# Graph network kernel: first edges found by products on TensorE, four buffers for h, lower halves made by GpSimd

**Profiler page.** How to read it: one execution, slowest core, us unless ns; L and a number is a source line. 1 busy time by engine, 2 the same in 40 slices (tenths; PEclk the granted TensorE clock), 3 DMA queues, 4 the chain that set the end, 5 groups by cost and what they waited for, 6 DMA issues and landing times.

```text
span 2307.1 us, 45500 instructions
## 1 busy us (share of the span) xinstructions
PE 1950.1 (85%) x13622; PEld 1734.2 (75%) x13623; DVE 1680.1 (73%) x2576; ACT 1716.5 (74%) x6085; POOL 1649.2 (71%) x1729
## 2 busy tenths in 40 slices
PE   1025998998998998998998998998989989989987
PEld 1003888887887887887887888887888888878887
DVE  7627677778778777777777776777787787786773
ACT  7415786887877877877878868878878878778782
POOL 6477777777777777777777777777777777777720
PEclk7557899999999999999999999999999999999998
DMA  8574544554545545544554544555545545455420
GB/s 269 184 250 154 162 161 158 163 161 161 177 150 163 178 150 162 174 155 157 173 160 154 172 158 152 172 160 155 169 159 163 162 160 172 152 157 176 150 85 8
DMA packets 135259, 372.45 MB, mean 161 GB/s; under 512 B 33948, under 2 KB 70236, under 8 KB 125260
## 3 DMA queue, kind: packets, MB, share of 16 engines
q0 software_dynamic: 92272, 329.69, 44.6%
q1 hardware_dynamic: 35822, 35.57, 5.0%
q10 hardware_dynamic: 7120, 6.71, 1.0%
HBM read 388.83 MB, written 12.85 MB: 174 GB/s over the span
## 4 chain that ended last, share of the span: by engine, by line
POOL 51%; issue 21%; ACT 9%; PE 8%; DVE 6%; DMA 5%; DVEq 0%; POOLq 0%; ACTq 0%
POOL rows L437 48%; PE pB L696 5%; ACT xneg L543 4%; DMA xblk<-in_edge,bnow 3%; POOL xblk L426 3%; ACT xown L557 2%; PE pF L696 1%; DVE part L1110 1%; PE acc L696 1%; DVE hot L1087 1%; ACT Wih L521 1%; DMA hsplit<-W1h 1%; DVE xblk L1105 1%; ACT zT L620 0%; DVE part L1101 0%
## 5 line engine op out<-in xcount | busy, mean ns | idle before, releaser
L437 POOL DMA_INDIRECT rows<-hsplit,sidxT x1563 | 1486.9, 951 | 503.1 <-issue 460.9
L543 ACT ACTIVATE xneg<-xblk,neg 128x96 f32<-128x96 f32 x2940 | 840.8, 467 | 316.4 <-DMA xblk<-in_edge,bnow 294.2
L696 PEld LDWEIGHTS pB<-h1T,Wih 128*128 128x128 f32 x4704 | 592.8, 207 | 41.4 <-issue 30.4
L696 PE MATMUL pB<-h1T,Wih 128*128 128x128 f32 x4704 | 602.4, 291 | 17.4 <-issue 14.5
L696 PE MATMUL acc<-rows,hot 128*128 x1764 | 426.4, 388 | 71.4 <-DMA rows<-hsplit,sidxT 70.9
L557 ACT ACTIVATE xown<-xblk,mask 128x96 f32<-128x96 f32 x1470 | 409.1, 462 | 0.0
L696 PEld LDWEIGHTS acc<-rows,hot 128*128 128x128 f16 x1764 | 241.2, 138 | 198.0 <-issue 90.6
L1101 DVE TENSOR_REDUCE part<-xneg 128x96 f32<-128x2880 f32 x98 | 308.9, 3152 | 89.7 <-ACT xneg L543 78.9
L696 PE MATMUL pB<-featT,W1e 96*128 96x128 f32 x2352 | 281.4, 277 | 0.2 <-ACT featT L488 0.2
L696 PEld LDWEIGHTS pB<-featT,W1e 96*128 96x128 f32 x2352 | 276.6, 193 | 5.3 <-ACT featT L488 0.4
L589 ACT ACTIVATE gio<-pB,gb 128x128 f32<-128x128 f32 x588 | 171.1, 361 | 141.8 <-PE pB L696 141.4
(11 more groups left out here) (186 smaller groups left out, 1861.3 us busy)
## 6 DMA issues: line engine op xcount, KB each, us to landing
rows<-hsplit,sidxT POOLq DMA_INDIRECT x1563, 2.8
xa<-in_x SPq DMA_DIRECT2D x49, 128.0 KB, 2.7
xf<-in_x SPq DMA_DIRECT2D x49, 128.0 KB
out<-ob SPq DMA_DIRECT2D x49, 128.0 KB
rows<-in_x SPq DMA_DIRECT2D x6, 896.0 KB, 8.9
hsplit<-W1h ACTq DMA_DIRECT2D x4, 896.0 KB, 4.3
Wih<-in_wih SPq DMA_DIRECT2D x3, 1024.0 KB, 8.9
hsplit<-W ACTq DMA_DIRECT2D x3, 896.0 KB, 4.4
```

The costliest lines, as they stand in the source:

```text
L437: pool.indirect_dma_start(rows[:, (u * GR + j) % RC, :], None, hsplit, bass.IndirectOffsetOnAxis(ap=sidxT[:, u * GR + j:u * GR + j + 1], a ...
L543: last = nc.scalar.activation(xnegT[:, :, k], xblk[r][:, k, :], ACT.Identity, bias=neg[:, r, k:k + 1])
L696: return nc.tensor.matmul(o, l, r, start=a, stop=b)
```

**Starting point.**

| | before |
|---|---|
| median of 3 runs | 2309.41 us (2304.87 to 2311.64) |
| profiled execution | 2308.8 us, span 2307.1 us |
| busy share PE, PEld, DVE, ACT, POOL | 85%, 75%, 73%, 74%, 71% |
| first row gather starts | 116.09 us |
| table of first edges ready | about 111.5 us |
| last slice pair, 2200 to 2307 us | PE 90.6 us busy, POOL 6.1 us |

**Computes.**

```python
h = maximum(layernorm(x), 0)
agg = segment_sum(h[src], dst)                       # layer 0
h = relu(agg @ W_rel + b_rel + h @ W_root)
i, f, g, o = split(h @ W_ih.T + b_ih + b_hh)
x = x + (sigmoid(o) * tanh(sigmoid(i) * tanh(g))) @ W_fc + b_fc
h = maximum(layernorm(x), 0)                         # layer 1
out1 = segment_sum(edge, dst); out2 = segment_max(edge, dst); out3 = out1 / maximum(count, 1)
x = x + relu(concat([h, out1, out2, out3, u]) @ W1 + b1) @ W2 + b2 + h
```

**Modification.** The gathers of blocks of 400 edges and ScalarE's coarse counts are gone. Each transposed block b of 128 chunks (128 edges each) gives, on VectorE, a matrix of 128 chunks x 768 nodes that is one where a node lies after the last destination of the chunk before and not after the last of its own chunk. TensorE multiplies it with the chunk's 128 destinations and its number, which selects for each node the chunk in which its edges begin; VectorE counts in these 128 values (128x128, from PSUM). h's halves have four buffers and not two, and GpSimd makes the lower halves, before its first row gather. The statistics of layer norm are handed to ScalarE in four steps (groups 0-1, 2-3, 4-5, 6) and not in two (0-3, 4-6). A branch for other inputs, not entered here, is widened.

```diff
-SB = 400
-NB = E // SB
+BT = 6
+REP = 2048
...
+        prev = sb("prev", [P, 13], f32)
+        endr = sb("endr", [P, 13], f32)
+        bbase = sb("bbase", [P, 13], f32)
...
         hs = [group(W1h[:, :, :].rearrange("p k m -> p (k m)"), 0, f16),
-              group(W2[:, :, :].rearrange("p k m -> p (k m)"), 0, f16)]
+              group(W2[:, :, :].rearrange("p k m -> p (k m)"), 0, f16),
+              group(W1e[:, :, :].rearrange("p k m -> p (k m)"), 0, f16),
+              group(x0f, 0, f16)]
...
-        raw = [w[:, 0:(NCB - 1) * P].rearrange("p (b c) -> p b c", c=P) for w in (x1f, xownf)]
-        raw_tail = [xownf[0:TAIL, 2000 + k * P:2000 + (k + 1) * P] for k in range(2)]
+        rawS = x1f[:, 0:(NCB - 1) * P].rearrange("p (b c) -> p b c", c=P)
+        rawS_tail = xownf[0:TAIL, 2000:2000 + P]
+        rawD = xownf[:, 0:NCB * (P + 1)].rearrange("p (b c) -> p b c", c=P + 1)
+        raw = [rawS, rawD[:, 0:NCB - 1, 0:P]]
+        raw_tail = [rawS_tail, rawD[0:TAIL, NCB - 1, 0:P]]
...
+        colB = x0f[:, 2048:2048 + BT * P]
+        uniq = [giof[:, q * BT * P:(q + 1) * BT * P] for q in range(2)]
+        junk = [zTf[:, q * P:(q + 1) * P] for q in range(8)]
...
+        found = [[b[:, q * (P + 1):(q + 1) * (P + 1)] for q in range(3)] for b in (acc[:, :], pE[:, :], pBf[0], pBf[1])]
+        FB = len(found)
...
+        def blocks_of(t):
+
+            return [b for b in range(NCB) if 4 * b - 1 <= t <= 4 * b + 4]
+
+        def tiles_of(b):
+
+            return [t for t in range(NT) if b in blocks_of(t)]
+
+        def last_of(t):
+
+            return t % 3 == 2 or t == NT - 1
+
+        def h_written(eng):
+
+            for q in range(len(hs)):
+                eng.wait_ge(h_out[q], 16 * len(range(q, NG, len(hs))))
...
-            sp.dma_start(erow_i, dst[0:E].rearrange("(b s) -> s b", s=SB)[SB - 1:SB, :],
+            ends = dst.rearrange("(k p) -> k p", p=P)[:, P - 1:P]
+            by_chunk = ends[0:(NCB - 1) * P, :].rearrange("(b c) o -> c (b o)", c=P)
+            sp.dma_start(prev[1:P, 0:NCB - 1].bitcast(i32), by_chunk[0:P - 1, :],
+                         allow_slow_non_contiguous=True).then_inc(l_e, 16)
+            sp.dma_start(prev[0:1, 1:NCB].bitcast(i32), by_chunk[P - 1:P, :],
+                         allow_slow_non_contiguous=True).then_inc(l_e, 16)
+            sp.dma_start(prev[1:TAIL, NCB - 1:NCB].bitcast(i32), ends[(NCB - 1) * P:NCH - 1, :],
                          allow_slow_non_contiguous=True).then_inc(l_e, 16)
...
+            const(nc.gpsimd.iota(rawD[:, :, P:P + 1], [[P, NCB], [0, 1]], 0, 1, allow_small_or_imprecise_dtypes=True))
+            const(nc.gpsimd.iota(bbase[:, :], [[4 * P, NCB]], -P, 0, allow_small_or_imprecise_dtypes=True))
+            const(nc.gpsimd.iota(colB, [[1, BT * P]], 0, 0, allow_small_or_imprecise_dtypes=True))
+            const(nc.gpsimd.memset(prev[0:1, 0:1].bitcast(i32), -1))
+            pool.wait_ge(consts, 10)
...
-            drows = dst[0:E].rearrange("(b s) -> b s", s=SB)
-            for t in range(NT):
-                pool.wait_ge(coarse_ready, t + 1)
-                if t >= SLOTS:
-                    pool.wait_ge(fine_used, t - SLOTS + 1)
-                pool.indirect_dma_start(fine[t % SLOTS], None, drows,
-                                        bass.IndirectOffsetOnAxis(ap=blku[:, t:t + 1], axis=0),
-                                        bounds_check=NB - 1, oob_is_err=False).then_inc(fine_in[t % SLOTS], 16)
-
-            for q in range(2):
-                pool.wait_ge(h_out[q], 16 * ((NG + 1 - q) // 2))
+            for g in range(NG):
+                pool.wait_ge(ln_h, g + 1)
+                nc.gpsimd.tensor_tensor(hs[g % len(hs)][:, :, D:2 * D], hg[g % 3], hs[g % len(hs)][:, :, 0:D],
+                                        ALU.subtract).then_inc(ln_split, 1)
+
+            h_written(pool)
             pool.wait_ge(sidx_ready, 1)
...
                 if first(f):
                     pool.wait_ge(bidx, 2)
+                    pool.wait_ge(zeroed, 2)
...
-            act.wait_ge(nodeh_ready, 1)
-            act.wait_ge(ends_ready, 1)
-            ends = pTA[:, :, :].rearrange("p a n -> p (a n)")[:, 0:NB]
-            for t in range(NT):
-                if t >= 3:
-                    act.wait_ge(coarse_done, t - 2)
-                last = nc.scalar.activation(cjunk[t % 3], ends, ACT.Sign, bias=nodeh[:, t:t + 1], scale=-1.0,
-                                            accum_out=blk[:, t:t + 1])
-                last.then_inc(coarse_done, 1)
-
             def write_h(g):
                 act.wait_ge(ln_split, g + 1)
                 act.dma_start(hsplit[g * LNG * P:(g + 1) * LNG * P, :].rearrange("(t p) d -> p t d", p=P),
-                              hs[g % 2]).then_inc(h_out[g % 2], 16)
+                              hs[g % len(hs)]).then_inc(h_out[g % len(hs)], 16)
 
 
             for g in range(NG):
                 act.wait_ge(ln_stats, g + 1)
-                if g >= 2:
-                    act.wait_ge(h_out[g % 2], 16 * (g // 2))
+                if g >= len(hs):
+                    act.wait_ge(h_out[g % len(hs)], 16 * (g // len(hs)))
                 if g >= 3:
                     act.wait_ge(ln_split, g - 2)
...
-                copy(hs[g % 2][:, :, 0:D], hg[g % 3]).then_inc(ln_h, 1)
+                copy(hs[g % len(hs)][:, :, 0:D], hg[g % 3]).then_inc(ln_h, 1)
...
-            pe.wait_ge(consts, 10)
-            pe.wait_ge(erow_ready, 1)
-            pTf = pTA[:, :, :].rearrange("p a n -> p (a n)")
-            mm(pTf[:, 0:NB], ones1, erow, True, True).then_inc(ends_ready, 1)
-
+            pe.wait_ge(consts, 13)
...
+            pe.wait_ge(sidx_ready, 1)
+            for b in range(NCB):
+                pe.wait_ge(uniq_ready, b + 1)
+                rows_b = P if b < NCB - 1 else TAIL
+                for t in tiles_of(b):
+                    if b == blocks_of(t)[0] and t % 3 == 0 and t // 3 >= FB:
+                        pe.wait_ge(found_used, t // 3 - FB + 1)
+                    at = (t - 4 * b + 1) * P
+                    last = mm(found[t // 3 % FB][t % 3], uniq[b % 2][0:rows_b, at:at + P], rawD[0:rows_b, b, :],
+                              t % 3 == 0 and b == blocks_of(t)[0], last_of(t) and b == blocks_of(t)[-1])
+                last.then_inc(uniq_used, 1)
...
-            dve.wait_ge(l_e, 16)
-            copy(erow, erow_i).then_inc(erow_ready, 1)
-            dve.wait_ge(consts, 10)
-            ts(nodeh[:, :], node[:, :], 0.5, None, ALU.subtract).then_inc(nodeh_ready, 1)
-
-            def coarse_out(g):
-                w = slice(g * LNG, (g + 1) * LNG)
-                dve.wait_ge(coarse_done, (g + 1) * LNG)
-                pro(ts(blk[:, w], blk[:, w], 0.5, float(NB // 2), ALU.mult, ALU.add))
-                pro(ts(blk[:, w], blk[:, w], float(NB - 1), None, ALU.min))
-                copy(blku[:, w], blk[:, w]).then_inc(coarse_ready, LNG)
-
-            def place(g):
-                for t in range(g * LNG, (g + 1) * LNG):
-
-                    dve.wait_ge(fine_in[t % SLOTS], 16 * (t // SLOTS + 1))
-                    if t >= 6:
-                        dve.wait_ge(fine_used, t - 5)
-                    ts(junk[t % 6], fine[t % SLOTS], node[:, t:t + 1], 0.0, ALU.is_lt, ALU.add,
-                       accum_out=start[:, t:t + 1]).then_inc(fine_used, 1)
-
...
-            def low_half(g):
-                dve.wait_ge(ln_h, g + 1)
-                tt(hs[g % 2][:, :, D:2 * D], hg[g % 3], hs[g % 2][:, :, 0:D], ALU.subtract).then_inc(ln_split, 1)
...
-            HALF = 4
+            def edges_of_blocks():
+
+                dve.wait_ge(l_e, 48)
+                dve.wait_ge(consts, 13)
+                copy(prev[:, 0:NCB - 1], prev[:, 0:NCB - 1].bitcast(i32))
+                pro(copy(prev[0:TAIL, NCB - 1:NCB], prev[0:TAIL, NCB - 1:NCB].bitcast(i32)))
+                tt(prev[:, 0:NCB - 1], prev[:, 0:NCB - 1], bbase[:, 0:NCB - 1], ALU.subtract)
+                tt(prev[0:TAIL, NCB - 1:NCB], prev[0:TAIL, NCB - 1:NCB], bbase[0:TAIL, NCB - 1:NCB], ALU.subtract)
+                tt(endr[:, 0:NCB - 1], rawD[:, 0:NCB - 1, P - 1], bbase[:, 0:NCB - 1], ALU.subtract)
+                pro(tt(endr[0:TAIL, NCB - 1:NCB], rawD[0:TAIL, NCB - 1:NCB, P - 1], bbase[0:TAIL, NCB - 1:NCB],
+                       ALU.subtract))
+
+            def chunk_of(b):
+
+                n = P if b < NCB - 1 else TAIL
+                if b >= 2:
+                    dve.wait_ge(uniq_used, b - 1)
+                u = uniq[b % 2][0:n, :]
+                pro(ts(u, colB[0:n, :], prev[0:n, b:b + 1], None, ALU.is_gt))
+                stt(u, colB[0:n, :], endr[0:n, b:b + 1], u, ALU.is_le, ALU.mult).then_inc(uniq_ready, 1)
+
+            def place(q):
+
+                n = min(3, NT - 3 * q)
+                dve.wait_ge(uniq_used, blocks_of(3 * q + n - 1)[-1] + 1)
+                for t in range(3 * q, 3 * q + n):
+                    if t >= len(junk):
+                        dve.wait_ge(below_done, t - len(junk) + 1)
```

(159 more changed lines are left out.)

5 lines of the change are left out of this document (removed).

**After the run.** Run time went down by 1.2%.

| | before | after |
|---|---|---|
| median | 2307.14 us (2304.27 to 2311.64, 4 runs) | 2279.08 us (2277.01 to 2281.56, 4 runs) |
| ratio to before | | 0.9877, 95% interval 0.9855 to 0.9899 |
| profiled span | 2307.1 us | 2278.9 us |
| first row gather starts | 116.09 us | 83.38 us |
| last value of the first-edge table | 111.5 us | 117.3 us |

The account below looks back on a forecast made before the run. The prediction took GpSimd's row gathers to bound the kernel, the end following their start: 2309 less 41 us for the earlier start plus 3 for waits makes 2271; it predicted 2272 us, range 2258 to 2292.

Parts of the forecast that it names:

- this bound and this mechanism: GpSimd's 1563 row gathers bound the kernel; the end follows that stream's start, 116.09 us before, when h's last group has landed.
- when ScalarE gets the statistics and ends its last group: Ahead of the gathers: first hand-over near 21 us, last near 53, 5.24 us a group, group 6 ended near 62.
- GpSimd's subtraction: On GpSimd ahead of the row gathers: 1792 elements at 6 us, scaled from an IOTA; the least certain term.
- The write: Between GpSimd's subtraction and the first row gather: 4.5 us, with the stream then starting near 75 us.
- 62 + 6 + 4.5: Start of the gather stream: ScalarE's group 6 ended near 62 us, 6 for GpSimd's subtraction, 4.5 for the write.
- A pair of compares: In VectorE's search: 13 pairs of 768 wide compares, about 1.7 us a pair, 22 in all.
- The 49 counts: In VectorE's search: 49 counts of 128 from PSUM with small steps, about 26 us.
- the table: First edges from VectorE's search: begun from 53 us, ready near 104 us, against 111 before.
- Waits for the edge indices: GpSimd ahead of the first edge gather, near 115 us: indices just about ready, 3 us taken off the gain.
- the forecast's way to a slower kernel: GpSimd subtractions of 12 us beside VectorE, searches twice the estimate: stream near 115, about 2318 us; chance of slower 0.02.

**Why the prediction came out right in direction and range, and 9 us too hopeful on the gain.**

**The main cause.** The kernel is bound by GpSimd's stream of 1563 row gathers, 1.25 us apart, and that stream starts when the last group of h has landed in HBM. The change brought this start from 116.09 to 83.38 us, and the time fell by 28 us (2307.14 to 2279.08). In seven kernels with starts from 72.2 to 106.7 us the span was the start plus 2190.5 to 2195.5 us; before the change it was the start plus 2191.0. The prediction named this bound and this mechanism, and both held. Forecast was 2272 us, with 2258 to 2292, so a gain of 37 us on the 2309 that it started from; the gain was 28.

**What made the start sooner.** No single part. One kernel had the search by products on TensorE, but the counts on ScalarE, two buffers and the lower halves on VectorE (in a somewhat other order) as they had been: its stream started at 106.65 us, 9.4 of the 32.7 us sooner than before. The other three parts together gave the remaining 23.3 us. Undone one at a time, two buffers cost 7.5 us (ScalarE's groups 7.7 us apart and not 5.2), ScalarE's counts cost 6.05 us (they delayed its first group by 17.6 us), and the lower halves back on VectorE gained 2.84 us. The parts sit in one chain, where taking one delay away uncovers the next, so their single worths don't add up to the joint one. What the hand-over of statistics in four steps and not in two is worth was not measured. In the kernel after the change the second hand-over, which two steps would make the first, came at 42.1 us; as counts that delayed ScalarE's first group to 44.4 us cost 6.05, some 6 us is a rough estimate for it, and not to be added to the worth of the counts.

**The step that failed: when ScalarE gets the statistics and ends its last group.** The prediction had the first hand-over near 21 us, the last near 53 and ScalarE's last group done near 62. Measured were 26.8, 67.7 and 74.0 us. The hand-over that counted was the third, at 58.4 us, for which ScalarE waited 5.87 us; from there it ran without a gap. Two causes lie ahead of it:
- The prediction left out the new loads of the chunks' last destinations, 6 KB in pieces of 4 bytes, put ahead of x on SyncE's queue. They held it until 12.1 us, and the first statistics began at 17.56 us instead of 8.63. This is shown: with these loads behind x, ScalarE's last group ended at 65.9 us, the stream started at 75.22 us, 8.16 sooner, and the kernel took 2274.21 us.
- The prediction spoke of GpSimd slowed by VectorE, and not of the reverse. Six VectorE instructions that met a GpSimd subtraction lasted until it ended or 0.42 us longer (0.17 us became up to 3.57 us, 0.61 up to 3.94), 17.3 us more in all, of which 7.4 us ahead of the third hand-over. With the halves back on VectorE, the long ones vanished and that hand-over came at 55.1 us. What the holding alone cost the start is not shown: there ScalarE waited for lower halves instead and ended only 0.84 us sooner, and 2.1 of the 2.84 us by which the stream started sooner came from the last half, which took 2.03 us on VectorE and 4.14 on GpSimd. With both corrections the stream started at 72.17 us and the kernel took 2269.09 us.

The Trainium skill's GPSIMD Engine Reference, section 1 (Specifications), says of GpSimd's SBUF interfaces that they are "Shared with VectorE (contention with DVE instructions in a 2-port perf mode or with two SBUF inputs)". The trace agrees for the three long ones with two SBUF inputs (one TENSOR_TENSOR, two SCALAR_TENSOR_TENSOR), and for the seven BATCH_NORM_STATS2, with one input, that ran beside the subtraction from 47.46 to 51.04 us and took their usual 2.38 us together. The other three long ones were TENSOR_SCALAR from SBUF, whose mode no row names. The size of the holding, up to 3.4 us, comes from the trace.

**The rest of the chain to the start.** GpSimd's subtraction was taken at 6 us in proportion to an IOTA; measured were 3.58 us, and 4.41 and 4.14 for the two at whose start VectorE ran a two-input compare. This gave back about 2 us at the end of the chain, since only the last one is on it. The write took 5.1 us from its issue at 78.29 us to the first gather, against 4.5. The forecast's own terms, 62 + 6 + 4.5, make 72.5 us and not the 75 that it names; these 2.5 us without a source were luck. So 12.0 us too late for ScalarE, less 1.9 for the subtraction, plus 0.6 for the write and 0.1 between the steps, less 2.5 give 8.3 of the 8.4 us between 75 and 83.4.

**The search: less work than forecast, begun later.** A pair of compares was taken at 1.7 us, though the quoted 0.62 us for 400 columns would by width give 2.4; it took 0.61 + 1.02. The 49 counts were taken at 26 us and took about 19. From the first compare to the last count VectorE needed 46 us against 48 forecast, but 6.6 of the 46 were two held compares: two misses that cancelled. It began at 68.2 us instead of 53, and clearing a buffer, left out of the sum, took 2.46 us more, so the table was ready at 117.3 us and not at 104 (53 + 48 is 101; the other 3 us have no source either).

**Waits for the edge indices.** Taken at 3 us; GpSimd waited 3.18 us. The size came out by misses that cancelled: the table was 13 us later than forecast, and the first edge gather could not have come before 125 us instead of 115, as the stream started 8.4 us later and its first 32 gathers took 2.0 us longer than before; and from the table to that gather the forecast allowed 14 us (104 to 118), where it took 11 (117.3 to 128.3).

Of the forecast's way to a slower kernel (subtractions of 12 us, searches twice as long) neither part came: 3.6 to 4.4 us, and 46 us.

**What to carry to other kernels.**

When one engine's stream bounds a kernel from its start to near its end, a microsecond by which the stream starts sooner is about one off the time, and a load put ahead on the queue that feeds its first stage can count almost in full: here 6 KB in 4-byte pieces cost 8 us of the start. Moving vector work to GpSimd beside a busy VectorE can be worth nothing, since each may stand still for the other, and here the same subtraction took 3.58 us on GpSimd and 2.02 on VectorE: look for instructions that end together with an instruction of the other engine. In a chain of hand-overs, undo the parts together as well as one by one before saying what each was worth.

**What the runs showed of the hardware that was not expected.**

- The load of 6 KB in 4-byte pieces was issued in 0.34 us, but the next load on SyncE's queue, of 48 bytes, then took 10.47 us to issue, and 17.76 and 14.43 us in the two kernels where both stood behind the loads of x. In the first case the DMA engines were almost idle. The view of stretches, after the change, from 6 to 12 us:

```profile
6.00:12.00 6.00, 3.54 (x16) 3.48 (x16) 0.00 (x0) 0.00 (x0) 2.81 (x3) 1.00 0.10 1
```

  The last column is the rate in GB/s, the one before it the busy share of the 16 DMA engines. The load of 6 KB writes to 127 partitions. The Trainium skill's "DMA: Bandwidth & Descriptors", section "Why a DMA increments its semaphore by 16 and not by 1", says that such a DMA runs on one engine alone, "127 partitions or a `[1, 1]` scalar → 1". The low share agrees with that, but no run here changed the number of partitions, so this cause is argued and not shown.
- The holding goes both ways: a subtraction that started 0.05 us after a VectorE compare with two inputs took 4.41 us and not 3.58, and single row gathers issued during the compares took 1.04 to 1.25 us and not 0.95. The kernel before already had a longer case: a gather of GpSimd's that started at 63.35 us, beside VectorE's subtraction from 63.20 to 65.22, took 2.73 us where its neighbours took 1.00.
- A VectorE instruction that was held ended with the GpSimd subtraction that it met (7 or 14 columns), or 0.42 us behind it (768 columns, 0.61 us by themselves).
